# Splitting turned attention probabilities: one operation of 1024 columns in place of two of 512

**Profiler page.** One profiled execution on the slowest core, in us unless ns is written; L12 is line 12 of the kernel. 1 busy time (PEld: TensorE's weight loads), 2 busy tenths in 40 slices (PEclk: granted clock), 3 DMA queues, 4 the chain that ended last, 5 costly groups with the idle time before them and its releaser, 6 DMA issues.

```text
span 2550.0 us, 34311 instructions
## 1 busy us (share of the span) xinstructions
PE 2464.3 (97%) x12104; PEld 2052.0 (80%) x12104; DVE 1493.9 (59%) x2128; ACT 1287.7 (50%) x1894; POOL 953.4 (37%) x669
## 2 busy tenths in 40 slices
PE   8899999999999999999999999999999999999995
PEld 7788888888888888888888787887878788787874
DVE  5656544565445655456532766566676656666667
ACT  5544434444344443444433565555555555655554
POOL 4632222322323223232222244544444454444445
PEclk9999999999999999999999999999999999999998
DMA  6711222112221122211252111211212111121200
GB/s 217 235 31 61 87 87 83 36 55 86 86 82 40 50 86 86 82 46 44 71 170 91 50 59 34 68 57 66 75 66 75 38 48 54 66 75 66 75 17 33
DMA packets 150892, 187.10 MB, mean 73 GB/s; under 512 B 58032, under 2 KB 66480, under 8 KB 150832
## 3 DMA queue, kind: packets, MB, share of 16 engines
q1 hardware_dynamic: 150832, 186.30, 22.2%
HBM read 110.25 MB, written 75.76 MB: 73 GB/s over the span
## 4 chain that ended last, share of the span: by engine, by line
PE 51%; issue 20%; POOL 16%; DVE 9%; ACT 3%; DMA 1%; POOLq 0%; SPq 0%; DVEq 0%; ACTq 0%
PE mlp L1309 17%; PE mlp L1331 13%; PE acc L1450 7%; PE acc L1358 6%; POOL probs L430 3%; POOL out_sb L465 2%; POOL q_lo L443 2%; POOL xo_lo L447 2%; POOL out_sb L467 2%; DVE row_max L954 2%; DVE probs L956 2%; PE acc L1432 2%; PE turned L1408 2%; PE acc L1433 1%; DVE pT_lo L984 1%
## 5 line engine op out<-in xcount | busy, mean ns | idle before, releaser
L430 POOL TENSOR_TENSOR probs<-probs,row_inv 128x1024 f32<-128x1024 f32 x126 | 240.5, 1908 | 769.5 <-DVE row_inv L977 545.7
L917 DVE TENSOR_TENSOR g_lo<-g_full,g_hi 128x512 fp32r<-128x512 f32 x256 | 216.3, 846 | 410.6 <-ACT g_hi L686 410.1
L619 ACT ACTIVATE probs<-probs 128x1024 f32<-128x1024 f32 x126 | 133.6, 1061 | 418.3 <-DVE probs L956 418.2
L680 ACT ACTIVATE g_full<-mlp,bias 128x512 f32<-128x512 f32 x256 | 176.1, 688 | 265.9 <-PE mlp L1309 264.7
L931 DVE TENSOR_TENSOR x_res<-mlp,x_res 128x512 f32<-128x512 f32 x192 | 132.1, 688 | 173.0 <-PE mlp L1331 172.2
L965 DVE TENSOR_REDUCE row_sum<-probs 128x16 f32<-128x1024 f32 x126 | 153.6, 1219 | 126.8 <-ACT probs L619 126.8
L447 POOL TENSOR_TENSOR xo_lo<-x_res,xo_hi 128x512 fp32r<-128x512 f32 x64 | 83.3, 1302 | 335.8 <-ACT xo_hi L694 335.8
L1309 PE MATMUL mlp<-h_hi,w1b_hi 128*128 128x512 f32 x512 | 204.2, 399 | 4.4 <-ACT g_full L680 4.4
L1358 PE MATMUL acc<-xo_hi,wq_hi 128*128 128x512 f32 x512 | 202.5, 395 | 5.2 <-DVE k_lo L1151 4.1
L1331 PE MATMUL mlp<-g_hi,w2b_hi 128*128 128x512 f32 x512 | 204.4, 399 | 0.3
L1309 PE MATMUL mlp<-h_hi,w1a_hi 128*128 128x512 f32 x512 | 200.8, 392 | 0.0
(11 more groups left out here) (185 smaller groups left out, 6073.9 us busy)
## 6 DMA issues: line engine op xcount, KB each, us to landing
x_in<-in_xT SPq DMA_DIRECT2D x16, 1024.0 KB, 7.3
x_res<-in_xT SPq DMA_DIRECT2D x16, 1024.0 KB, 12.4
x_hi_scratch<-h_hi SPq DMA_DIRECT2D x16, 1024.0 KB, 9.2
x_lo_scratch<-h_lo SPq DMA_DIRECT2D x16, 1024.0 KB, 11.3
y_scratch<-x_res SPq DMA_DIRECT2D x16, 1024.0 KB, 4.7
h_hi<-x_hi_scratch SPq DMA_DIRECT2D x16, 1024.0 KB, 5.4
h_lo<-x_lo_scratch SPq DMA_DIRECT2D x16, 1024.0 KB, 7.9
x_res<-y_scratch SPq DMA_DIRECT2D x16, 1024.0 KB, 5.3
```

Of the source, the lines that this page charges most:

```text
L430: pool.tensor_tensor(p3, p3, row_inv[:, c % 2].unsqueeze(2).to_broadcast([P, HEADS, S]), ALU.mult).then_inc(probs_ready, 1)
L619: act.activation(probs_of(a, c), probs_of(a, c), ACT.Exp, scale=SCALE).then_inc(exp_made, 1)
L680: act.activation(g_full[:, j % 2], mlp[:, j % 2], ACT.Gelu_apprx_tanh, bias=b1[:, JH * second + j:JH * second + j + 1]).then_inc(gelu_made, 1)
L917: dve.tensor_tensor(g_lo[:, j % 4], g_full[:, j % 2], g_hi[:, j % 4], ALU.subtract).then_inc(g_lo_made, 1)
```

**Starting point.**

| what | value |
|---|---|
| time, median of 3 runs | 2550.44 us (2550.15 to 2550.56) |
| profiled execution, its own time | 2551.89 us |
| its span in the profile | 2550.0 us |
| granted TensorE clock, mean | 0.994 |
| TensorE (PE) busy | 2464.3 us, 97% |
| VectorE (DVE) busy | 1493.9 us, 59% |
| ScalarE (ACT) busy | 1287.7 us, 50% |
| GpSimd (POOL) busy | 953.4 us, 37% |

**Reference program.**

```python
# layer 0
q, k, v = x @ Wq + bq, inp @ Wk + bk, inp @ Wv + bv          # split into 16 heads of 32
attn = softmax(einsum('bthd,bshd->bhts', q, k) / sqrt(32))
x = x + einsum('bhts,bshd->bthd', attn, v).reshape(b, t, 512) @ Wo + bo
x = x + gelu(x @ W1 + b1) @ W2 + b2
...
# layer 1
Q, K, V = relu(x @ Wq.T + bq), relu(ctx @ Wk.T + bk), relu(ctx @ Wv.T + bv)
scores = where(masks, Q K^T / sqrt(32), NEG)
out = (softmax(scores) * query_mask) V + x
out = gamma * (out - mean) / (std + 1e-8) + beta
```

**Modification.** The high copy of a chunk becomes one activation of 1024 columns that waits for all eight transposes, and the subtraction one operation of 1024 columns that waits for that copy. `pT_lo_made` counts one per chunk instead of two, so the turn of a chunk waits once, for the whole subtraction of the chunk before, ahead of its first transpose; `values` and `query_sums` wait for the same subtractions as they did.

```diff
@@ high_probs (ScalarE)
                 wait(act, v_ready, 4 * a.n + c - 1)
-                for e in range(2):
-                    act.wait_ge(t_ready, 8 * a.n + 2 * c + e + 1)
-                    act.activation(pT_hi[:, c % 2, e], turned[:, e], ACT.Copy).then_inc(pT_hi_made, 1)
+                act.wait_ge(t_ready, 8 * a.n + 2 * c + 2)
+                act.activation(pT_hi[:, c % 2], turned[:], ACT.Copy).then_inc(pT_hi_made, 1)
@@ low_probs (VectorE)
-                for e in range(2):
-                    dve.wait_ge(pT_hi_made, 8 * a.n + 2 * c + e + 1)
-                    dve.tensor_tensor(pT_lo[:, c % 2, e], turned[:, e], pT_hi[:, c % 2, e],
-                                      ALU.subtract).then_inc(pT_lo_made, 1)
+                dve.wait_ge(pT_hi_made, 4 * a.n + c + 1)
+                dve.tensor_tensor(pT_lo[:, c % 2], turned[:], pT_hi[:, c % 2], ALU.subtract).then_inc(pT_lo_made, 1)
@@ query_sums (TensorE)
-                pe.wait_ge(pT_lo_made, 8 * a.n - 1)
+                pe.wait_ge(pT_lo_made, 4 * a.n)
@@ turn (TensorE)
+                wait(pe, pT_lo_made, 4 * a.n + c)
                 for e in range(2):
-                    wait(pe, pT_lo_made, 8 * a.n + 2 * c + e - 1)
                     for b in range(QB):
@@ values (TensorE)
-                pe.wait_ge(pT_lo_made, 2 * n + 2)
+                pe.wait_ge(pT_lo_made, n + 1)
```

**Effect.** The edit hardly moved the run time (+0.38%).

| kernel | median | runs | ratio to before |
|---|---|---|---|
| before | 2551.45 us (2550.15 to 2555.12) | 6 | |
| changed | 2561.66 us (2559.86 to 2563.59) | 6 | 1.0038, 95% interval 1.0025 to 1.0051 |

The changed kernel is slower by 0.38%, that is 9.7 us (6.4 to 13.0 us by the interval; the two medians lie 10.2 us apart). All differences in us that stand beside a ratio are that ratio times the median before. The profiled execution, the slowest of the six, has a span of 2561.7 us and a mean granted clock of 0.991.

A forecast was written before the change was run, and what follows sets the result against it. The prediction took TensorE, busy for 97% of the span, as the bound. It added 12 waits of about 0.5 us, 6 us, plus a few other turns, less a little from shorter VectorE work: 2556.2 us, between 2549.5 and 2562.5.

The forecast's parts named there:

- Direction and mechanism: Fourth-chunk transposes on TensorE: go-ahead moves from about 0.65 to 1.22 us after the subtraction's start, slower by over 0.2% chance 0.51.
- The price, 12 waits of 0.5 us: Transposes' weight loads on TensorE: 12 waits for the subtraction lengthen by about 0.5 us each, 6 us.
- Losing the overlap should cost nothing: Copy on ScalarE beside subtraction on VectorE: losing their overlap costs nothing, as VectorE sat idle for the copy only twice.
- The saving: VectorE subtractions: one of 1024 columns for two of 512 saves 0.07 us per chunk; ScalarE copies gain no more.
- The strongest rival: TensorE's later softmax waits swallow the delay; 9 us less VectorE work, a third on the chain: 2547.4 us; no own chance.

**Why the prediction was right, and where it was too low.**

**Main cause.** Between the first tile of layer 0 and the last tile of layer 1 lie 30 periods, in which attention runs beside MLP matmuls. In each of them TensorE must transpose (turn) the fourth chunk of probabilities into the two PSUM banks that the third chunk's subtraction still reads. With two subtractions the first bank came free half-way; with one both come free at the end. Moving only that wait to the end of both subtractions, with all operations left as pairs, took 2560.48 us against 2550.56 us of the kernel before; the whole change took 2561.66 us against 2551.45 us. The wait of the transposes' matmuls for the subtraction went from 2.1 to 11.0 us with the wait alone and to 10.7 us with the whole change, and stayed at 2.1 us with the copy alone merged.

**Direction and mechanism: right.** The prediction said slower, because TensorE sets the pace and its go-ahead moves from 0.65 to 1.22 us after the subtraction's start (measured: 0.69 to 1.22), and gave 2556.2 us with a range to 2562.5. The trace shows just that: weight loads that began while the second half was still being subtracted now begin 0.11 us after the whole.

**The price, 12 waits of 0.5 us: too few turns, each too dear.** The prediction counted 12 waits of weight loads for the subtraction and charged 0.5 us for each, 6 us. The two layers did get 2.2 + 4.7 = 6.9 us later, but by 30 turns of 0.15 us (layer 0) or 0.3 us (layer 1). That the sums lie so close is luck. The 12 waits were 6 turns with two waits each, one before the first weight load and one before the fifth:

```profile
1883.49 0.42 PEld L1408 LDWEIGHTS turned<-ident,probs 128*128 128x128 f32 x4 [0.67 <-DVE pT_lo L984]
1884.08 0.42 PEld L1408 LDWEIGHTS turned<-ident,probs 128*128 128x128 f32 x4 [0.17 <-DVE pT_lo L984]
```

The other 9 tight turns of layer 1 stand under "issue" in the waits view. The 15 of layer 0 had a margin of 0.4 us, which the change used up, so no wait stood there to be counted. Each turn's weight loads did get 0.45 us (layer 0) or about 0.56 us (layer 1) more idle time, near the price: 15 x 0.45 + 15 x 0.56 = 15 us. Less than half of it arrived. In layer 0 the weight loads used to run 0.24 us ahead of their matmuls, and that lead took up nearly half. In layer 1 the turn's first matmul starts some 0.52 us later, but no second wait follows, the eight transposes pass faster (0.82 in place of 0.92 or 1.01 us from the first to the matmul behind them), and the rest of the period brings the delay down to 0.3 us.

**"Losing the overlap should cost nothing": the step that failed.** The prediction put the lost overlap of copy and subtraction at nothing, since VectorE had waited for the copy only twice. It is nearly right in the periods, where MLP matmuls lie between the chunks: with the copy alone merged, VectorE stood idle for the copy 36 times and the periods still cost under 1 us. It is wrong in the last tile, which has no MLP beside it. There the first copy used to run beside the last four transposes and the second beside the first subtraction, and losing that made the last chunk's values wait 2.43 us in place of 1.41. From a chunk's first transpose to its values the changed kernel takes 5.30, 4.34 and 4.23 us for the last three chunks, where it was 4.58, 4.13 and 3.30: 1.9 us in all. The change in the first and last tile alone took 2553.11 us against 2550.56 us, 2.8 us by the ratio of the runs (0.5 to 5.1). Both idle gaps in the trace of before lay in the last tile, exactly where nothing hides them.

**The saving: right in size, and small.** The prediction read 0.07 us per chunk from an operation of the same size, and it came out: one subtraction of 1024 columns took 1.224 us, the pair 1.29 us; a copy 1.024 us, the pair 1.07 us. VectorE's busy time fell by 5.1 us in all. Some of it is seen in layer 1, where one subtraction ends sooner than two: the whole change costs 4.7 us there and the wait alone, with pairs, 6.7 (one trace of each). In layer 0 it is the other way, 2.2 against 1.4 us: there the subtraction starts only behind the whole copy (0.22 us idle). The Trainium skill (Perfetto Trace Analysis, "Optimizing Scalar/DVE Operations") says grouping helps "if the engine is saturated", and "If Scalar/Vector aren't saturated, but are causing bubbles on other engines, breaking up instructions may allow work to be completed sooner." This case agrees, in the reverse direction: joining them moved the transposes' wait from 2.1 to 10.7 us.

**The strongest rival**, that later waits for the softmax swallow the delay and the freed VectorE time shortens the softmax, did not happen: TensorE's wait for the normalised probabilities is 23.8 us in both traces.

**What stays open.** The first tile of the changed kernel's trace is 2.2 us later than before. The same change in the first and last tile alone made it 0.1 us later, so its cause is not shown. And about 1.3 of the 3.6 us lost in the last tile fall on its first score products, which ran mostly at half clock (1.2 GHz) in the changed kernel and with the change in the first and last tile alone, but at full clock in the kernel before and with the wait alone, the copy alone or the 30 periods alone changed. The windows lines of the changed kernel and then of the kernel before (us; busy time and instructions of PE, PEld, DVE, ACT and POOL; granted clock; DMA share; GB/s), the second line of each being the score products:

```profile
2504.50:2506.50 2.00, 0.94 (x8) 0.86 (x8) 1.15 (x1) 1.95 (x3) 2.00 (x2) 1.00 0.00 0
2506.50:2510.50 4.00, 3.90 (x20) 3.90 (x21) 2.25 (x5) 0.42 (x1) 1.28 (x2) 0.57 0.01 4
```

```profile
2496.70:2498.70 2.00, 0.93 (x8) 0.84 (x8) 1.17 (x1) 1.95 (x3) 2.00 (x3) 1.00 0.00 0
...
2498.00:2502.00 4.00, 3.21 (x25) 3.18 (x26) 3.43 (x6) 1.13 (x1) 1.98 (x2) 1.00 0.01 4
```

Ahead of them TensorE had been busy for 0.93 or 0.94 of 2.00 us at 2.4 GHz in all six traces, behind the same wait of 1.16 us for the queries, and the joined operations of the last tile come only after these products. So nothing in the traces puts these 1.3 us down to the change; what brought the half clock in two of six is not shown. Without them the last tile costs 2.3 us, which agrees with the 2.4 us of the copy alone. How much of the rest is the clock's is not separated: behind the score products the granted clock was 0.70 in the changed kernel and 0.78 before.

**What to carry to other kernels.**

Joining two operations on an engine that is not the bottleneck saves a little there (here 0.07 us a pair) and makes everyone who waited for the first half wait for the whole (here until 1.22 in place of 0.69 us). Before doing it, look at each waiter of the first half, and at the margin as well as at the waits: a wait that stands nowhere in the trace because the margin is 0.4 us can still be lost. A wait added to weight loads is not yet time: read it from the start of the matmuls, and at the end of the period. And read the first and last stage by themselves: a chain that is hidden in the steady periods is bare there.

**What was not expected.**

Four half-clock stretches stand inside the two layers in six traces, each at another place. Each cost 1.6 us on TensorE's path at once and 1.3 us by the end of its period. All four begin within 0.6 us of the first turn of a period of layer 1, right behind a wait of 1.9 us for the probabilities; that wait stands six times in each trace, so 4 of 36 were followed by half clock. Together with a first tile that varies by up to 2 us either way, these stretches are as large as the differences between single executions of one kernel (2547.91 to 2554.67 us for the kernel before), so a stage is better compared by the lateness gained in it than by the end time of one trace.
